# Expert layer and diffusion step on one core: the second product follows the hidden rows by one row, expert numbers are fetched ahead

### Which function is being tuned?

```python
B, S, D, F, R, E, ALPHA = 32, 128, 128, 512, 16, 8, 2.0
hidden  = x @ wi.T + ALPHA * (x @ common_wi_a.T) @ common_wi_b.T + expert_lora(x, ids, wi_a, wi_b)
hidden  = relu(hidden)                                    # [B, S, F]
out     = hidden @ wo.T + ALPHA * (hidden @ common_wo_a.T) @ common_wo_b.T + expert_lora(hidden, ids, wo_a, wo_b)
y       = x + out                                         # [B, S, D]
lap_x   = y[.., d-1] - 2 y + y[.., d+1]                    # along D, reflecting
lap_y   = y[s-1, ..] - 2 y + y[s+1, ..]                    # along S, reflecting
result  = y + zX * lap_x + zY * lap_y + zR * y * (1 - y)   # zX, zY, zR: one scalar per row b
```

### What was edited?

- The second product starts at row 4 with two output rows for each hidden row (t = 4, 5, 6 give rows 0 to 5) and from row 7 on follows one row behind (`outs_after`). At the last t both remaining rows are made.
- `Y_AT` moves from 8 to 5 and `LAP_AT` with it from 9 to 6; `RES_AT` becomes `Y_AT + 4`, so `res` of a group falls to the same t as `y` and `q` of the next, behind them and ahead of its `y_lo` (VectorE takes `y_lo` one t later).
- ScalarE scales `w` in two pairs of rows, one and two rows after `y_hi`.
- Expert numbers are read from `itok_sb` before the waits; the first ones before the last additions into `w1`.
- The merges of the second layer come in two fours (after the first merge, and after hidden row 1) in place of four, two and two.
- The packed factor arrays `ab1`, `ab2` are split into `a1`, `b1`, `a2`, `b2`; `a1`, `b1[1]`, and behind them `itok` and `z`, are issued by ScalarE; SyncE waits for `b1[0]` before it issues `a2`, `b2`, `wo` and the rest.
- In the last group `lap_scaled` of group 6 comes before the third `q` in place of the fourth.

```diff
--- before.py
+++ after.py
@@ -21,17 +21,18 @@
 J = 4
 Q = E // J
 KT_ROWS = P // J
-AB = D + F
 
 NS = 8
 NH = 8
-LAG = 4
+
+
+LEAD = 4
 WARMUPS = 7
 
-Y_AT = 2 * GROUP
+Y_AT = GROUP + 1
 Y_LO_AT = Y_AT + 1
 LAP_AT = Y_AT + 1
-RES_AT = Y_AT + 3
+RES_AT = Y_AT + 4
 
 W1_ADDED = (0, 1, 2, 4, 5, 6)
 W1_SCALED = (3, 7)
@@ -39,7 +40,7 @@
 W2_SCALED = (3, 7)
 
 
-def build(nc, itok, z, ab1, ab2, wiT, woT, xs, xt, out):
+def build(nc, itok, z, a1, b1, a2, b2, wiT, woT, xs, xt, out):
     with ExitStack() as ctx:
         def sb(name, shape, dt=F32):
             return ctx.enter_context(nc.sbuf_tensor(name, shape, dt))
@@ -49,8 +50,10 @@
 
         bank = [ctx.enter_context(nc.psum_tensor(f"bank{i}", [P, 512], F32)) for i in range(8)]
 
-        ab1_sb = sb("ab1_sb", [P, Q, AB])
-        ab2_sb = sb("ab2_sb", [P, Q, AB])
+        a1_sb = sb("a1_sb", [P, Q, D])
+        b1_sb = sb("b1_sb", [P, Q, F])
+        a2_sb = sb("a2_sb", [P, Q, F])
+        b2_sb = sb("b2_sb", [P, Q, D])
         wi_sb = sb("wi_sb", [P, F])
         wo_sb = sb("wo_sb", [P, F])
         itok_sb = sb("itok_sb", [1, B], I32)
@@ -82,8 +85,10 @@
 
         ld_itok = sem("ld_itok")
         ld_z = sem("ld_z")
-        ld_ab1 = [sem(f"ld_ab1_{i}") for i in range(Q)]
-        ld_ab2 = [sem(f"ld_ab2_{i}") for i in range(Q)]
+        ld_a1 = sem("ld_a1")
+        ld_b1 = [sem(f"ld_b1_{i}") for i in range(Q)]
+        ld_a2 = [sem(f"ld_a2_{i}") for i in range(Q)]
+        ld_b2 = sem("ld_b2")
         ld_wi = sem("ld_wi")
         ld_wo = sem("ld_wo")
         ld_x = [sem(f"ld_x{g}") for g in range(NG)]
@@ -150,6 +155,14 @@
             g, off = divmod(t - at, GROUP)
             return g if off == 0 and g >= 0 else None
 
+        def outs_after(t):
+
+            if t < LEAD:
+                return ()
+            if t < LEAD + 3:
+                return 2 * (t - LEAD), 2 * (t - LEAD) + 1
+            return (t - 1, t) if t == B - 1 else (t - 1,)
+
         def by_act(b):
             return b in (1, 2) or (b > 4 and b % 4 == 3)
 
@@ -161,13 +174,14 @@
 
         @block.sync
         def _(sp):
-            sp.dma_start(ab1_sb[:, 0], ab1[0]).then_inc(ld_ab1[0], 16)
+            sp.dma_start(b1_sb[:, 0], b1[0]).then_inc(ld_b1[0], 16)
             sp.dma_start(wi_sb[:], wiT).then_inc(ld_wi, 16)
-            sp.dma_start(ab1_sb[:, 1], ab1[1]).then_inc(ld_ab1[1], 16)
             sp.dma_start(xT[:, 0:GROUP].rearrange("d j s -> d (j s)"), xt[0]).then_inc(ld_xT[0], 16)
-            sp.dma_start(ab2_sb[:, 0], ab2[0]).then_inc(ld_ab2[0], 16)
+            sp.wait_ge(ld_b1[0], 16)
+            sp.dma_start(a2_sb[:, 0], a2[0]).then_inc(ld_a2[0], 16)
+            sp.dma_start(b2_sb[:].rearrange("p q d -> p (q d)"), b2).then_inc(ld_b2, 16)
             sp.dma_start(wo_sb[:], woT).then_inc(ld_wo, 16)
-            sp.dma_start(ab2_sb[:, 1], ab2[1]).then_inc(ld_ab2[1], 16)
+            sp.dma_start(a2_sb[:, 1], a2[1]).then_inc(ld_a2[1], 16)
             for g in range(NG):
                 if g + 1 < NG:
                     sp.dma_start(xT[:, (g + 1) * GROUP:(g + 2) * GROUP].rearrange("d j s -> d (j s)"),
@@ -234,13 +248,17 @@
 
         @block.scalar
         def _(act):
+            act.dma_start(a1_sb[:].rearrange("p q d -> p (q d)"), a1).then_inc(ld_a1, 16)
+            act.dma_start(b1_sb[:, 1], b1[1]).then_inc(ld_b1[1], 16)
             act.dma_start(itok_sb[:], itok).then_inc(ld_itok, 16)
             act.dma_start(z_sb[:].rearrange("p n b -> p (n b)"), z.to_broadcast([P, 3 * B])).then_inc(ld_z, 16)
             act.wait_ge(warm_made, 1)
             nc.scalar.activation(act_warm[:], warm[:, 0:1], ACT.Copy)
 
-            def fill_slot(b):
-                e = act.value_load(itok_sb[0:1, b:b + 1], min_val=0, max_val=E - 1)
+            def expert_of(b):
+                return act.value_load(itok_sb[0:1, b:b + 1], min_val=0, max_val=E - 1)
+
+            def fill_slot(b, e):
                 if b >= NS:
                     act.wait_ge(h_ready, b - NS + 1)
                 nc.scalar.activation(w1_slot[:, b % NS], w1[:, bass.ds(e, 1)].rearrange("p a f -> p (a f)"),
@@ -257,43 +275,48 @@
                                      scale=ALPHA).then_inc(w2_scaled, 1)
 
             scale_w1(0)
-            scale_w1(1)
             act.wait_ge(lap_made, 6)
             nc.scalar.activation(lap_r[:], lap_t[:], ACT.Copy).then_inc(lap_rounded, 1)
             act.wait_ge(ld_itok, 16)
+            first_experts = [expert_of(1), expert_of(2)]
+            scale_w1(1)
+            scale_w2(0, 4, bank[3])
             act.wait_ge(w1_added, len(W1_ADDED))
             act.wait_ge(w1_finished, len(W1_SCALED))
-            fill_slot(1)
-            fill_slot(2)
+            fill_slot(1, first_experts[0])
+            fill_slot(2, first_experts[1])
             act.wait_ge(ld_z, 16)
 
-            for t in range(B + 1):
-                if t < B:
-                    act.wait_ge(h_ready, t + 1)
-                    if t >= NH:
-                        act.wait_ge(o_done, t - NH + 1)
-                    nc.scalar.activation(hT[:, t % NH].rearrange("p c s -> p (c s)"), h_bank[t % 2][:, :],
-                                         ACT.Relu).then_inc(relu_done, 1)
-                if t == 0:
-                    scale_w2(0, 4, bank[3])
-                if t == 2:
+            def scale_rows(g, rows):
+                for n in rows:
+                    b = GROUP * g + n
+                    last = nc.scalar.activation(w[:, g % 2, n], y[:, g % 2, n], ACT.Copy, scale=z_sb[:, 0, b:b + 1])
+                return last
+
+            for t in range(B):
+                act.wait_ge(h_ready, t + 1)
+                if t >= NH:
+                    act.wait_ge(o_done, t - NH + 1)
+                nc.scalar.activation(hT[:, t % NH].rearrange("p c s -> p (c s)"), h_bank[t % 2][:, :],
+                                     ACT.Relu).then_inc(relu_done, 1)
+                if t == 1:
                     scale_w2(1, 8, bank[1])
                 if t + 3 < B and t + 3 > 4 and by_act(t + 3):
-                    fill_slot(t + 3)
+                    fill_slot(t + 3, expert_of(t + 3))
                 g = group_at(t, Y_AT)
                 if g is not None:
                     k = g % 2
                     act.wait_ge(y_done, g + 1)
                     nc.scalar.activation(y_hi[:, k], y[:, k].rearrange("p j d -> p (j d)"),
                                          ACT.Copy).then_inc(y_hi_done, 1)
-                    for n in range(GROUP):
-                        last = nc.scalar.activation(w[:, k, n], y[:, k, n], ACT.Copy,
-                                                    scale=z_sb[:, 0, GROUP * g + n:GROUP * g + n + 1])
-                    last.then_inc(w_done, 1)
+                if group_at(t, Y_AT + 1) is not None:
+                    scale_rows(group_at(t, Y_AT + 1), (0, 1))
+                if group_at(t, Y_AT + 2) is not None:
+                    scale_rows(group_at(t, Y_AT + 2), (2, 3)).then_inc(w_done, 1)
 
             act.wait_ge(coef, 3)
             for n in range(GROUP):
-                if n == GROUP - 1:
+                if n == GROUP - 2:
                     act.wait_ge(lap_ready, BEFORE + 1)
                     for row in range(GROUP):
                         b = GROUP * BEFORE + row
@@ -307,8 +330,10 @@
         def _(dve):
             nc.vector.memset(warm[:], 0.0).then_inc(warm_made, 1)
 
-            def fill_slot(b):
-                e = dve.value_load(itok_sb[0:1, b:b + 1], min_val=0, max_val=E - 1)
+            def expert_of(b):
+                return dve.value_load(itok_sb[0:1, b:b + 1], min_val=0, max_val=E - 1)
+
+            def fill_slot(b, e):
                 if b >= NS:
                     dve.wait_ge(h_ready, b - NS + 1)
                 nc.vector.tensor_copy(w1_slot[:, b % NS], w1[:, bass.ds(e, 1)].rearrange("p a f -> p (a f)"))\
@@ -316,13 +341,15 @@
 
             dve.wait_ge(ld_wi, 16)
             for m in W1_ADDED:
+                if m == J:
+                    dve.wait_ge(ld_itok, 16)
+                    first_experts = [expert_of(0), expert_of(3)]
                 dve.wait_ge(m1_ready, m + 1)
                 nc.vector.scalar_tensor_tensor(out=w1[:, m], in0=bank[m][:, :], scalar=ALPHA, in1=wi_sb[:],
                                                op0=ALU.mult, op1=ALU.add).then_inc(w1_added, 1)
-            dve.wait_ge(ld_itok, 16)
             dve.wait_ge(w1_added, len(W1_ADDED))
             dve.wait_ge(w1_finished, len(W1_SCALED))
-            fill_slot(0)
+            fill_slot(0, first_experts[0])
 
             def add_w2(n, m2_count, from_bank):
                 dve.wait_ge(m2_ready, m2_count)
@@ -332,14 +359,14 @@
             dve.wait_ge(ld_wo, 16)
             add_w2(0, 4, bank[0])
             add_w2(1, 4, bank[1])
-            fill_slot(3)
             add_w2(2, 4, bank[2])
-            add_w2(3, 6, bank[4])
-            fill_slot(4)
-            add_w2(4, 6, bank[5])
+            fill_slot(3, first_experts[1])
```

(72 more changed lines are left out.)

### What does the profiler show before the change?

How to read it: one execution, slowest core, us unless ns; L and a number is a source line. 1 busy time by engine, 2 the same in 40 slices (tenths; PEclk the granted TensorE clock), 3 DMA queues, 4 the chain that set the end, 5 groups by cost and what they waited for, 6 DMA issues and landing times. The chain is left out here.

```text
span 90.9 us, 2047 instructions
## 1 busy us (share of the span) xinstructions
PE 76.1 (84%) x638; PEld 69.7 (77%) x638; DVE 54.8 (60%) x125; ACT 42.7 (47%) x91; POOL 36.8 (41%) x44
## 2 busy tenths in 40 slices
PE   5986949974999989989998998999899989995200
PEld 5913848964999889979996997999799979982100
DVE  0018778955005774964869386659738524899980
ACT  2312254283224943492286349525922954566200
POOL 5105503150000683169046606832690555099700
PEclk9999999999999999999999999999999999999985
DMA  2779999960000000200020020002001100200041
GB/s 28 243 215 412 394 388 387 380 233 1 4 0 7 0 0 0 115 4 7 19 96 0 0 115 7 0 0 115 0 4 57 66 0 0 115 7 0 0 173 58
DMA packets 4619, 8.30 MB, mean 91 GB/s; under 512 B 642, under 2 KB 898, under 8 KB 4610
## 3 DMA queue, kind: packets, MB, share of 16 engines
q1 hardware_dynamic: 4464, 8.13, 24.5%
q10 hardware_dynamic: 146, 0.05, 0.3%
HBM read 6.08 MB, written 2.10 MB: 90 GB/s over the span
## 5 line engine op out<-in xcount | busy, mean ns | idle before, releaser
L505 PE MATMUL bank<-w,hT 128*128 x256 | 33.7, 276 | 1.6 <-ACT hT L275 1.6
L497 PE MATMUL bank<-xT,w_slot 128*128 128x128 f32 x256 | 33.9, 276 | 1.2 <-DVE w_slot L314 1.2
L497 PEld LDWEIGHTS bank<-xT,w_slot 128*128 128x128 f32 x256 | 31.5, 192 | 2.2 <-issue 1.3
L505 PEld LDWEIGHTS bank<-w,hT 128*128 128x128 f32 x256 | 31.0, 192 | 2.3 <-issue 2.2
L275 ACT ACTIVATE hT<-bank 128x512 f32<-128x512 f32 x32 | 19.0, 593 | 29.3 <-PE bank L497 29.3
L217 POOL TENSOR_TENSOR point<-q,y 128x512 f32<-128x512 f32 x7 | 10.0, 1425 | 29.9 <-DVE q L369 29.9
L314 DVE COPY w_slot<-w 128x512 f32 x23 | 13.6, 593 | 3.6 <-issue 2.7
L352 DVE SCALAR_TENSOR_TENSOR res<-bank,z_sb,local 128x128 f32<-128x128 f32 x28 | 8.0, 344 | 10.6 <-POOL local L225 10.5
L364 DVE TENSOR_TENSOR y<-bank,x_sb 128x512 f32<-128x512 f32 x7 | 4.8, 692 | 7.6 <-PE bank L505 7.6
L219 POOL TENSOR_TENSOR side<-w 128x504 f32<-128x504 f32 x7 | 7.5, 1068 | 4.6 <-ACT w L290 4.6
L376 DVE TENSOR_TENSOR y_lo<-y,y_hi 128x512 fp32r<-128x512 f32 x7 | 6.7, 953 | 4.3 <-ACT y_hi L287 4.3
(11 more groups left out here) (34 smaller groups left out, 44.0 us busy)
## 6 DMA issues: line engine op xcount, KB each, us to landing
xT<-in_xt SPq DMA_DIRECT2D x8, 256.0 KB, 7.4
x_sb<-in_xs SPq DMA_DIRECT2D x8, 256.0 KB, 8.0
out<-res SPq DMA_DIRECT2D x7, 256.0 KB, 2.0
ab_sb<-in_ab SPq DMA_DIRECT2D x4, 320.0 KB, 6.2
wi_sb<-in_wiT SPq DMA_DIRECT2D x1, 256.0 KB, 5.3
wo_sb<-in_woT SPq DMA_DIRECT2D x1, 256.0 KB, 6.7
out<-res SPq DMA_DIRECT2D x2, 128.0 KB, 1.7
z_sb<-in_z ACTq DMA_DIRECT2D x1, 48.0 KB, 5.4
```

Of the source, the lines that this page charges most:

```text
L497: last = nc.tensor.matmul(h_bank[b % 2][:, c * S:(c + 1) * S], w1_slot[:, b % NS, c * P:(c + 1) * P], xT[:, b], start=True, stop=True)
L505: last = nc.tensor.matmul(acc, hT[:, b % NH, c], w2[:, bass.ds(e, 1), c * D:(c + 1) * D].rearrange("p a d -> p (a d)"), start=(c == 0), st ...
```

### How fast was the old version?

| | |
|---|---|
| time, median of 3 | 93.61 us (92.58 to 95.2) |
| profiled execution, its own time | 92.77 us |
| its span in the profile | 90.9 us |
| TensorE matmul busy | 76.1 us (84%) |
| VectorE busy | 54.8 us (60%) |
| ScalarE busy | 42.7 us (47%) |
| GpSimd busy | 36.8 us (41%) |
| granted TensorE clock, mean | 0.985 |

### What was expected?

TensorE was taken to bound the kernel from first hidden to last output row. Savings of 0.8 and 1.6 (head) and 1.0 (tail), less 2.0 (middle), gave 1.4 us less: from 93.61 to 92.2 us, range 90.2 to 94.2.

### Faster or slower?

New time over old: 1.0099, so slower.

The changed kernel takes 94.06 us in the median (93.23 to 94.44), the kernel before 93.2 us in the runs beside it (92.58 to 95.2). The ratio is 1.0099, 95% interval 1.0064 to 1.0134: slower by about 1%, where 92.2 us was forecast. The profiled execution has a span of 92.2 us, against 90.9 before. From 22 to 78 us TensorE's granted clock is 1.00 in both kernels (the upper level, 2.4 GHz), so the clock has no part in what follows.

A forecast was written before the change was run, and what follows sets the result against it.

The forecast's parts named there:

- sum for the middle: Mid-kernel: each of some six Laplacians was to wait about 0.3 us more for y_lo, 2 us lost.
- Head, first slot copy: Head, before the first slot copy: early fetch of expert numbers removes most of 1.33 us of issue; 0.8 us saved.
- Head, first output row: Head: four merges at once let GpSimd finish earlier, so the first output row no longer waits; 1.6 us saved.
- Middle, the wait for y_lo: Mid-kernel: res on VectorE between q and y_lo makes each of six Laplacians wait about 0.3 us more.
- end points of its chain: VectorE's chain from y: 0.7 + 1.1 + 1.1 + 0.45 + 0.7, ending 4.4 us after the group's last output row, before 4.1.
- Tail: Behind the last output row: VectorE's 6.3 us become about 5.3, GpSimd still running beside it; 1 us saved.
- The path to the slower side: Contended y_lo (0.98 us), Laplacian 0.8 us later per group, fetches eating the head's saving: 94.6 us; slower by over 2%: 0.11.

### Why was the prediction wrong?

The main cause of the measured outcome is what the change put around the Laplacian. Ahead of it VectorE now makes res of the group before between q and y_lo, so y_lo starts 3.5 us after y and TensorE waits 4.2 us for it in all, before 2.3. Behind it TensorE now fetches its next expert number with no matmuls queued. Between the start of the first output row and the end of the last the kernel lost 5.5 us (66.0 against 60.5), more than the 4.1 us by which the head became shorter. With only the order on VectorE turned round (res behind y_lo) the kernel took 86.94 us, 0.934 of the kernel before (0.922 to 0.945), in place of 94.06. With only TensorE's fetch put back behind the hidden row it took 90.99 us, 0.979 of the kernel before (0.967 to 0.991). The second product's shorter lag is not what costs: both runs keep it.

The step of the prediction that failed is its sum for the middle, 2.0 us lost: it held the wait for y_lo alone and put TensorE's fetch of expert numbers at nothing.

Point by point:

- Head, first slot copy: forecast 0.8 us earlier, measured 1.9 (10.10 in place of 12.02). Of these, 1.2 come from the fetch (the copy starts 0.15 us behind the last addition, not 1.33), and 0.7 from the second four merges, which no longer wait for their factors: the six additions end at 9.95 in place of 10.69. The two fetches put ahead of the last additions cost nothing that the trace shows. The forecast took them for a cost and did not count the split of the loads over two queues, which is the likely reason that the factors land earlier; no run has the split alone.
- Head, first output row: forecast 1.6 us saved between the first hidden and the first output row, measured 2.2 (6.8 in place of 9.0). The mechanism was right: GpSimd's last addition into w2 ends at 15.9 in place of 20.5, and the wait is gone.
- Middle, the wait for y_lo: this part was right in kind and size. It rises by 1.9 us in all, and in each group of the mid-kernel the Laplacian starts 0.31 us later behind the last output row, forecast 0.3. Only the end points of its chain were off: y_lo ends 4.2 us behind the group's last output row and before 3.9, where the forecast had 4.4 and 4.1, and its own terms add up to 4.05.
- Middle, what was missing: TensorE's fetch of the next expert number now stands directly behind the Laplacian's two matmuls. The profile shows it as "issue": the next hidden row starts 0.77 us behind the Laplacian in place of 0.57, and the output row after that follows 0.08 us late. With the wait that is 0.6 us a group. From the first Laplacian of a group to the seventh it makes 3.9 us (52.97 us after for 48 rows, 48.16 before for 47, a row at 0.89). Behind the seventh, where two fetches in a row leave a gap of 0.95 us, another 1.2 us are lost, and ahead of the first, where the rows come in twos, 0.4: together the 5.5 us. With the fetch put back behind the hidden row, the stretch of the output rows took 62.8 us. That is 2.3 us more than before, near the 2.0 that were forecast. Of the difference to 66.0, 0.6 us only moved ahead of the first output row.
- The two causes meet. With res behind y_lo and the fetch left where the change put it, the hidden row follows the Laplacian after 0.56 us, and from one Laplacian to the next it is 7.61 us, a figure that is the same with the fetch moved as well. So in mid-kernel the single fetch costs something only where TensorE has run dry while it waited for y_lo, and the wait costs its own length and what it uncovers. Two fetches in a row cost 0.4 us even behind a Laplacian that had not waited.
- The forecast measured the new order against the old and took the old wait for given. It did not see what the change offered: y_hi no longer stands behind a slot copy on ScalarE (1.4 us after y, before 2.3), so y_lo could start 2.2 us after y, and most Laplacians would not wait at all. With res moved behind y_lo, the time from one Laplacian to the next falls from 8.29 us before to 7.61. The change gave that away for the res operations.
- Tail: forecast 1.0 us saved, measured 0.1. The forecast named what would hold it, GpSimd beside VectorE, but counted a gain all the same. The side of the two border columns on VectorE takes 0.99 us in place of 0.15 while GpSimd's side runs, and two local operations take 1.70 while GpSimd's local ends at 85.72. Two more side operations, at 86.06 and 86.78, take 0.80 and 0.68 us in place of 0.28 and 0.15 beside GpSimd's res of group 6. With w of group 6 scaled at once, so that GpSimd's side and local of that group end earlier, the stretch from the last output row to the last res fell from 6.1 to 4.2 us and the kernel took 92.12 us, 0.988 of the kernel before (0.974 to 1.001). Against their durations without GpSimd, VectorE's operations lost some 3.0 us from 82.99 on in the changed kernel, and some 0.9 with that order. That run shows that this contention kept the tail and that the forecast's reason for it, w scaled only in the last row, is the right one.
- That VectorE is held until the GpSimd operation ends, and not merely slowed, agrees with the Trainium skill, "SBUF — State Buffer", section "Who interferes with whom": a VectorE instruction with two inputs in SBUF contends with a GpSimd instruction that reads SBUF, and the one that comes second blocks. By the same section an instruction with one SBUF input outside the fast copy modes does not contend; the trace agrees, as the four res, with one input in PSUM, took 1.11 us beside GpSimd's point and 1.13 before, where GpSimd stood idle.
- Sum: forecast 0.8 + 1.6 - 2.0 + 1.0 = 1.4 us less; measured in the span 1.9 + 2.2 - 5.5 + 0.1 = -1.3, that is 1.3 us more. The middle alone is 3.5 us off. That the time came out only 1.9 us above the 92.2 forecast is luck: the head gave 1.7 us more than was counted and hid part of the miss. The path to the slower side, 94.6 us, was near the time but for wrong reasons, a contended y_lo and fetches that eat the head's saving: after the change y_lo mostly takes its plain 0.68 us, and the head gained more than forecast.

Open is how long one fetch takes by itself. Only what it uncovers was measured: 0.27 us a group for one, 0.95 us for two.

### What carries over to other kernels?

When a step moves by one turn of a software pipeline, list the order on every engine in the new turn and ask what now stands ahead of the operation that the bottleneck waits for; here an operation that nobody waits for stood ahead of one that TensorE waits for, and one number in the schedule was worth 7 us. In this kernel a fetch was hidden as long as matmuls were queued behind which it ran: place it where the engine has a full row ahead, not right behind a wait. In a tail, look at which engine starts its last long operation when, since a late GpSimd operation holds VectorE's short ones.

### What did the runs show of the hardware?

- A fetch of a register value on TensorE's queue is free behind a row of eight matmul passes in mid-kernel (the next row follows at its usual 0.89 us) and costs about 0.27 us directly behind a Laplacian that was late. Two in a row left a gap of 0.95 us behind a late Laplacian, and cost 0.4 us behind one that was not late.
- A row of eight passes that starts right behind a gap takes 1.13 us, one right behind other matmuls 1.05.
- A VectorE operation of 0.15 us with two SBUF inputs took 0.99 us beside a GpSimd operation of 1.14 us: it ended with it (83.98 and 83.95). Four operations with one input in PSUM took 1.11 us beside GpSimd and 1.13 with GpSimd idle.
